# A two-layer cross-attention kernel: gamma and beta in PSUM for VectorE in the last block, and inverse deviations by single columns

### What does this kernel compute?

```python
def reference(x, ctx_1024, ...):
    # layer 0
    scores = einsum('bsd,btd->bst', x, ctx)
    ti = einsum('bst,btd->bsd', softmax(scores), ctx)
    x = tanh(concat([x, ti]) @ trans_W + trans_b) + x
    # layer 1
    Q, K, V = split_heads(x @ Wq.T + bq), split_heads(ctx @ Wk.T + bk), split_heads(ctx @ Wv.T + bv)
    attn = softmax(Q @ K.T * scale)
    x = x + merge_heads(attn @ V) @ Wo.T + bo
    mu, var = mean(x), mean((x - mu) ** 2)
    return (x - mu) * rsqrt(var + 1e-5) * gamma + beta
```

### Which lines change?

- ScalarE gets two copies more at the end: the rows of gamma and beta go from the SBUF tensor `bcast` into the PSUM banks `acc[0]` and `acc[1]`, behind its normalisations and ahead of the two square roots. Each copy raises the new semaphore `bcast_copied`.
- VectorE's centring waits for the first copy and reads gamma from `acc[0]`; its scaling waits for both and reads beta from `acc[1]`. The last addition of beta to half of tile 0 reads `acc[1]` as well.
- In `roots7` the reciprocal stays one operation over two columns. The three steps behind it, each over two columns with two tensor inputs, become six tensor_scalar operations over one column each, whose scalars are columns; tile 3 and tile 2 alternate. Tile 3 may be scaled one step before tile 2.

```diff
--- before.py
+++ after.py
@@ -219,6 +219,7 @@
         ROOT_STEPS = 9
         last_stored = sem("last_stored")
         scaled_0, tile0_done = sem("scaled_0"), sem("tile0_done")
+        bcast_copied = sem("bcast_copied")
         sum7_step, av7, att7_hi, att7_lo, stats7_step = (
             sem(n) for n in ("sum7_step", "av7", "att7_hi", "att7_lo", "stats7_step"))
         x_lo, h_lo, p_norm, y_step = (sem(n) for n in ("x_lo", "h_lo", "p_norm", "y_step"))
@@ -910,6 +911,10 @@
                     attended7_hi(1, c)
                 for n in (3, TILES):
                     normalise_tail(n)
+                act.wait_ge(rows_in, 16)
+                act.wait_ge(att7_lo, 2 * CHUNKS)
+                for i in range(2):
+                    act.copy(acc[i], bcast[:, i, :]).then_inc(bcast_copied, 1)
                 deviation(2)
                 deviation(3)
 
@@ -1208,28 +1213,32 @@
 
                 def roots7():
 
-                    tiles = slice(2, TILES)
-                    y, half_y2 = rstd7[:, tiles], ysq7[:, tiles]
                     dve.wait_ge(std_done, 2)
-                    dve.reciprocal(y, std[:, tiles]).then_inc(last_root_step, 1)
+                    dve.reciprocal(rstd7[:, 2:TILES], std[:, 2:TILES]).then_inc(last_root_step, 1)
                     dve.wait_ge(last_root_step, 1)
-                    dve.scalar_tensor_tensor(out=half_y2, in0=y, scalar=-0.5, in1=y, op0=ALU.mult, op1=ALU.mult).then_inc(last_root_step, 1)
-                    dve.wait_ge(last_root_step, 2)
-                    dve.tensor_tensor(half_y2, half_y2, var7[:, tiles], ALU.mult).then_inc(last_root_step, 1)
-                    dve.wait_ge(last_root_step, 3)
-                    dve.scalar_tensor_tensor(out=y, in0=half_y2, scalar=1.5, in1=y, op0=ALU.add, op1=ALU.mult).then_inc(last_root_step, 1)
+                    columns = [slice(t, t + 1) for t in (3, 2)]
+                    for tile in columns:
+                        dve.tensor_scalar(ysq7[:, tile], rstd7[:, tile], rstd7[:, tile], -0.5, ALU.mult, ALU.mult).then_inc(last_root_step, 1)
+                    for i, tile in enumerate(columns):
+                        dve.wait_ge(last_root_step, 2 + i)
+                        dve.tensor_scalar(ysq7[:, tile], ysq7[:, tile], var7[:, tile], 1.5, ALU.mult, ALU.add).then_inc(last_root_step, 1)
+                    for i, tile in enumerate(columns):
+                        dve.wait_ge(last_root_step, 4 + i)
+                        dve.tensor_scalar(rstd7[:, tile], ysq7[:, tile], rstd7[:, tile], None, ALU.mult).then_inc(last_root_step, 1)
 
                 def centred7(t):
-                    dve.scalar_tensor_tensor(out=r7[:, t, :], in0=r7[:, t, :], scalar=mv7[:, t, 0:1], in1=bcast[:, 0, :],
+                    dve.wait_ge(bcast_copied, 1)
+                    dve.scalar_tensor_tensor(out=r7[:, t, :], in0=r7[:, t, :], scalar=mv7[:, t, 0:1], in1=acc[0],
                                              op0=ALU.subtract, op1=ALU.mult).then_inc(centred7_done, 1)
 
                 def scaled_result7(t, cols):
                     dve.wait_ge(centred7_done, t)
+                    dve.wait_ge(bcast_copied, 2)
                     if t == 1:
                         dve.wait_ge(root7_step, ROOT_STEPS)
                     else:
-                        dve.wait_ge(last_root_step, 4)
-                    dve.scalar_tensor_tensor(out=r7[:, t, cols], in0=r7[:, t, cols], scalar=rstd7[:, t:t + 1], in1=bcast[:, 1, cols],
+                        dve.wait_ge(last_root_step, 6 if t == 3 else 7)
+                    dve.scalar_tensor_tensor(out=r7[:, t, cols], in0=r7[:, t, cols], scalar=rstd7[:, t:t + 1], in1=acc[1][:, cols],
                                              op0=ALU.mult, op1=ALU.add).then_inc(last_tile_done, 1)
 
                 attended_lo(st, 0)
@@ -1279,7 +1288,7 @@
                 scaled_result7(3, slice(HALF, D))
                 scaled_result7(2, slice(0, D))
                 dve.wait_ge(scaled_0, 1)
-                dve.tensor_tensor(r7[:, 0, HALF:], r7[:, 0, HALF:], bcast[:, 1, HALF:], ALU.add).then_inc(tile0_done, 1)
+                dve.tensor_tensor(r7[:, 0, HALF:], r7[:, 0, HALF:], acc[1][:, HALF:], ALU.add).then_inc(tile0_done, 1)
 
             first = Step(0)
             for c in range(CHUNKS):
```

### What does the profiler show before the change?

How to read it: one execution, slowest core, us unless ns; L and a number is a source line. 1 busy time by engine, 2 the same in 40 slices (tenths; PEclk the granted TensorE clock), 3 DMA queues, 4 the chain that set the end, 5 groups by cost and what they waited for, 6 DMA issues and landing times.

```text
span 464.7 us, 7324 instructions
## 1 busy us (share of the span) xinstructions
PE 449.8 (97%) x2340; PEld 376.5 (81%) x2340; DVE 364.9 (79%) x524; ACT 240.0 (52%) x385; POOL 232.2 (50%) x236
## 2 busy tenths in 40 slices
PE   8999999999999999999999999999999999999990
PEld 7888887788878888788887888878887888888880
DVE  4885797779885897669886798668886798788987
ACT  5674646822477226942468135851469225755540
POOL 2031066411668246681568428681458517653585
PEclk9999999999999999999999999999999999999996
DMA  7999147540042530525033450526024350047013
GB/s 258 352 294 229 23 107 166 181 82 12 2 135 69 139 89 26 175 69 140 0 89 115 110 116 0 158 90 158 1 50 155 98 106 2 23 142 199 1 45 136
DMA packets 58268, 50.44 MB, mean 109 GB/s; under 512 B 23680, under 2 KB 40832, under 8 KB 58240
## 3 DMA queue, kind: packets, MB, share of 16 engines
q1 hardware_dynamic: 58240, 50.09, 38.5%
HBM read 28.58 MB, written 20.97 MB: 107 GB/s over the span
## 4 chain that ended last, share of the span: by engine, by line
PE 85%; DVE 6%; issue 3%; ACT 2%; DMA 1%; POOL 1%; SPq 1%; DVEq 0%; ACTq 0%; POOLq 0%
PE acc L412 31%; PE out_ps L412 28%; PE sc_ps L412 14%; PE pT_ps L533 4%; PE pT_ps L447 3%; PE acc L489 2%; PE acc L490 2%; DMA hf<-w 1%; DVE pT_s L1061 1%; ACT pT_s L784 1%; PE pT_ps L412 1%; DVE xf L1223 1%; PE pT_ps L458 1%; PE pT_ps L620 1%; DVE hf L996 1%
## 5 line engine op out<-in xcount | busy, mean ns | idle before, releaser
L1345 POOL TENSOR_TENSOR s<-s,rden 128x1024 f32<-128x1024 f32 x28 | 58.1, 2076 | 127.2 <-DVE rden L1056 127.2
L412 PE MATMUL acc<-x_s,w_s 128*128 128x512 f32 x384 | 96.1, 398 | 0.0
L412 PE MATMUL out_ps<-wo_s,act_s 128*128 128x512 f32 x360 | 91.4, 399 | 0.2
L412 PEld LDWEIGHTS acc<-x_s,w_s 128*128 128x128 f32 x384 | 70.4, 188 | 15.3
L412 PEld LDWEIGHTS out_ps<-wo_s,act_s 128*128 128x128 f32 x360 | 65.5, 188 | 14.4 <-DVE act_s L990 0.8
L778 ACT ACTIVATE s<-s 128x1024 f32<-128x1024 f32 x28 | 29.7, 1062 | 75.1 <-DVE s L1045 75.1
L412 PEld LDWEIGHTS sc_ps<-k_bd,q_s 128*128 128x128 f32 x360 | 46.8, 190 | 2.9 <-DVE q_s L990 0.3
L412 PE MATMUL out_ps<-act_s,wq_s 128*128 128x512 f32 x192 | 48.2, 399 | 0.3 <-DVE act_s L1000 0.3
L412 PE MATMUL sc_ps<-k_bd,q_s 128*128 128x256 f32 x360 | 48.0, 283 | 0.0
L412 PE MATMUL acc<-act_s,wq_s 128*128 128x512 f32 x192 | 47.9, 399 | 0.0
L1368 POOL TENSOR_TENSOR r<-r,bcast 128x512 f32<-128x512 f32 x28 | 36.0, 1287 | 20.8 <-ACT r L800 20.8
(11 more groups left out here) (167 smaller groups left out, 760.7 us busy)
## 6 DMA issues: line engine op xcount, KB each, us to landing
h_scr<-h_turn SPq DMA_DIRECT2D x32, 256.0 KB, 4.9
r<-h_scr SPq DMA_DIRECT2D x28, 256.0 KB, 2.7
out<-r SPq DMA_DIRECT2D x28, 256.0 KB, 2.0
xf<-xT SPq DMA_DIRECT2D x6, 1024.0 KB, 5.6
xf<-xT SPq DMA_DIRECT2D x8, 256.0 KB, 5.0
cw_b<-cw_scr SPq DMA_DIRECT2D x6, 256.0 KB, 3.9
hf<-w SPq DMA_DIRECT2D x4, 256.0 KB, 4.4
h_turn<-wkT SPq DMA_DIRECT2D x4, 256.0 KB, 6.1
```

What stands on the lines that cost most here:

```text
L412: mm = pe.matmul(out_ap, stat(a, k), mov(b, k), start=first and k == ks[0] and j == 0, stop=last and k == ks[-1] and j == 2)
L1345: pool.tensor_tensor(p, p, rden[:, t, :].unsqueeze(2).to_broadcast((P, HEADS, KEYS)), ALU.mult).then_inc(p_norm, PART)
```

### How long did it take before?

| what | value |
|---|---|
| time, median of 3 runs | 466.23 us (466.17 to 466.54) |
| time of the profiled execution | 466.49 us |
| span of the profile | 464.7 us |
| PE (TensorE) busy | 449.8 us (97%) |
| DVE (VectorE) busy | 364.9 us (79%) |
| ACT (ScalarE) busy | 240.0 us (52%) |
| POOL (GpSimd) busy | 232.2 us (50%) |

### Did it help?

Run time stayed within half a per cent, up by 0.16%.

| | before | after |
|---|---|---|
| time, median of 20 runs each on one chip | 466.51 us | 467.25 us |
| ratio after / before | | 1.0016 (95% interval 1.001 to 1.0023) |
| profiled execution: device time, span | 466.49, 464.7 us | 467.23, 465.0 us |
| VectorE instructions on the page | 524 | 527 |

A forecast was written before the change was run, and what follows sets the result against it. VectorE's chain over the last block was taken to set the end. A 3.08 us delay less gains of 1.16 and 1.27 us gave +0.65 us, less about 0.2 us for GpSimd about +0.5 us: 466.7 us, range 465.9 to 467.3.

The forecast's parts named there:

- The delay of the first centring: VectorE's last chain: first centring waits for the gamma copy, starting 3.85 us later, of which 3.08 us reach the chain.
- less 0.2 us for GpSimd: GpSimd's roots for tile 0 will run without the early centring beside them, estimated to give back about 0.2 us.
- a stretch where TensorE has finished: The change was said to act in the last twelve microseconds, with TensorE finished and VectorE's chain setting the end.
- The centrings at 0.74 us each: Last two centrings, gamma in PSUM: 1.48 us expected for 2.64 us, a gain of 1.16 us.
- The root steps: Two root steps stretched to 1.02 and 0.57 us fall to about 0.16 us each as single-column steps, gaining 1.27 us.
- the sum: Tail of the kernel: 3.08 - 1.16 - 1.27 = +0.65 us, about +0.5 us after GpSimd's estimated 0.2 us.

### Why was the prediction right, and where its terms were off?

The main cause of the outcome: the copy of gamma comes late and holds VectorE's last chain back by 2.70 us, a little more than the 2.35 us that the rest of the change gives there. ScalarE copies only behind its normalisation of tile 0, which waits for GpSimd. The first centring (the mean taken off, times gamma, for tile 1) waited 3.50 us for it and started at 452.89 us, not 449.28 us. With the two copies put ahead of that normalisation, and nothing else changed, that wait was 0.81 us and the kernel took 464.15 us, where the kernel before took 466.39 us on that chip, and the changed kernel 467.25 us. The prediction forecast 466.7 us and a difference within 0.2%; measured were 467.25 us and +0.16%.

**The delay of the first centring (predicted 3.85 us, of which 3.08 us reach the chain, less 0.2 us for GpSimd).** Right in mechanism: 3.61 us, of which 2.70 us were left when the centring of tiles 2 and 3 began. It is smaller because GpSimd's roots for tile 0, relieved of the early centring beside them, ran 0.23 us faster (the estimate was 0.2 us: `half_var` took 0.20 us, before 0.44 us) and a copy took 0.58 us, not 0.62 us. The wait is so costly because VectorE works in order: the centring of tile 1 itself is not urgent, but the residual sum of tile 2 stands behind it. Its product was ready at 450.71 us, and the sum began at 453.56 us. The prediction also put the change into a stretch where TensorE has finished. TensorE made the products of tile 3 until 453.5 us, in both kernels, but no VectorE operation waited for them.

**The centrings at 0.74 us each (predicted gain 1.16 us).** They take 1.40 us for 2.64 us. From their start to the reciprocal it is 1.31 us, before 2.57 us: a gain of 1.26 us. But the reason given, gamma in PSUM, does not decide it alone: late enough, these two miss GpSimd's work and are as short from SBUF. With gamma read from SBUF again, and the copies and waits kept, these two took 1.41 us as well, since GpSimd had ended as they began. The PSUM operands are worth 1.7 us there all the same, in other places: without them the first centring took 1.70 us for 0.75 us and the scaling of tile 1 took 1.38 us for 0.75 us, both beside GpSimd, and the kernel took 468.96 us. The Trainium skill, page "SBUF — State Buffer", section "Who interferes with whom", has it that a VectorE instruction with two SBUF inputs contends with a GpSimd instruction that reads SBUF, while one with at most one SBUF input, outside the 2-port performance modes, does not. This case's traces agree, with 1.70 us for the centring with both tensors in SBUF and 0.75 us with gamma in PSUM, each started 0.12 to 0.13 us behind the start of the same GpSimd addition.

**The root steps (predicted gain 1.27 us).** These steps make the inverse deviations of tiles 2 and 3. The time from the reciprocal to the first scaling fell from 2.13 to 1.04 us, a gain of 1.09 us, and this step of the prediction went wrong in its reason. The prediction gave the gain to the single-column form. With the old steps put back into the changed kernel the same stretch took 0.89 us: the change's own delay had moved them behind GpSimd's last operation, which ended at 458.71 us, so nothing was there to stretch them. Six steps in place of three cost 0.15 us. The form does what was hoped only where GpSimd is still at work: in the kernel before, with the single-column steps alone, it was 1.00 us for 2.13 us. Even there the time fell by 0.4 us only (465.98 us; ratio 0.9988, 0.9979 to 0.9997), because the scalings behind moved up beside GpSimd and stretched from 1.54 to 2.01 us, and because device time less span rose by 0.33 us, the next point.

**What the sum left out.** By the rows of the timeline the sum is 2.70 - 1.26 - 1.09 = +0.35 us, and the last operations do come 0.34 us later. The device time rose by 0.74 us. The missing part lies outside the first to the last instruction: the median of device time less span was 1.79 to 1.84 us in every kernel with 524 VectorE instructions and 2.15 to 2.20 us in every one with 527. Three operations that do nothing, put into the kernel before where VectorE is idle, brought it to 2.17 us with the span unchanged. So about half of the slowdown goes with the number of VectorE instructions, which the single-column form raised, and with the old root steps in the changed kernel the time was 466.52 us, level with the kernel before (1.0003, 0.9994 to 1.0012). Why three instructions cost this was not settled, and fewer than three more were not tried.

That the forecast held is partly luck. The gain of the root steps came near its size for a reason that the sum did not have: the delay moved them behind GpSimd's work. It moved the last centrings too, and GpSimd had only 0.70 us of work left when they began. The sum overstated the loss in the tail (+0.45 us against +0.35 us) and had nothing for the 0.35 us outside it. Of the 0.55 us between 466.7 and 467.25 us, 0.28 us is the kernel before itself, which the sum took at 466.23 us (three runs) and which measured 466.51 us over twenty.

### What carries over to other kernels?

When an operand moves to a faster place, look at who writes it there and what stands ahead of that writer in its own queue; here the same two copies, put ahead of one normalisation in ScalarE's program, turn +0.16% into -0.48%. A contention gain is to be worked out in the schedule after the change and not in the one before: a delay can take an operation out of its neighbour's way, and a gain can push the next one into it. In a tail where tenths of a microsecond count, compare device time less span too, since extra instructions can cost there what no row shows.

### What did the runs show of the hardware that was not expected?

- Three VectorE instructions more than 524 added 0.31 to 0.38 us to the device time outside the span, in all five kernels that had them; two more ScalarE instructions (387 for 385, in the kernel with the old root steps) added nothing (1.82 us against 1.84 us).
- The stretch beside GpSimd is far longer than the small operation itself: a two-column operation with two SBUF inputs took 1.02 us beside GpSimd and 0.16 us alone, while single-column operations with column scalars took 0.33 to 0.34 us for two in both cases.
- The stretched operation ends with GpSimd's operation, or about half a microsecond behind it when it is a long one. In the kernel before, the two long root steps ended at 459.08 and 459.89 us, and the GpSimd operations beside them at 459.07 and 459.87 us. With gamma read from SBUF again in the changed kernel, the first centring began at 453.26 us beside a GpSimd operation that ended at 454.40 us, and itself ended 0.56 us behind that, at 454.96 us.
- GpSimd is stretched as well: its 128x512 operation took 1.53 to 1.72 us when it began while a VectorE operation on 512 columns with two SBUF inputs was at work, and 1.26 to 1.28 us beside those with one input in PSUM.
- ScalarE's 128x512 f32 copy from SBUF into PSUM took 0.58 us, a copy into SBUF (rounded to fp32r) 0.62 us. The Trainium skill, page "ScalarE: Activation LUTs", section "Step-by-step: what each stage is for", calls PSUM the lower-latency destination for ScalarE; the two numbers point the same way, though the operations are not quite alike.
